# Two expert slots opened from nine token tiles, slot 0 started in the front, and the slot list built in three pieces

## The diff under test

The rows of slots 0 and 1 come from the first nine token tiles (blocks 0 and 1 and one tile of block 2), counted apart from the twelve; their scatters have a semaphore of their own. Slots 2 to 4 are listed from the rest of the twelve tiles. The list of the first five slots is longer by some steps for it. The weights are no longer loaded ahead of the rows. All four engines' orders of the front are new; among the rest, the totals for the first five slots (`tot_2`) stand behind `U_3`, where they stood ahead of `PT0_3`. Slot 0's turn, its copy and its up-projections are tokens of the front (`turn_0`, `x0`, `up0_0`, `up1_0`), behind `rka_3`, the totals (`sum_3`) and `gex_3`; the 14 and 3 fillers behind `rka_3` are gone, the three fillers ahead of it are ten (`late_10`), and eight (`late_8`) stand between slot 0's turn and its up-projections. The list of the other 19 slots is built in three pieces, behind the products of slots 0, 1 and 2. The diff, cut (declarations, column widths, the constant input and the middle of the two lists are left out; of the engines' orders it shows the ends, where the change acts; the operations of the list of 19 slots are the old ones, only divided):

```diff
+OPEN_TILES = 2 * TILES + 1
+OPEN = -(-(OPEN_TILES * P * TOPK - EXPERTS * (2 * P - 1)) // (2 * P))
 LISTED = TOKENS * TOPK // P + EXPERTS - 1 - 2 * HEAD
...
-WARM_FIRST, WARM_LAST, WARM_END = 5, 14, 22
+WARM_FIRST, WARM_END = 5, 22
...
-PT1_1 tx_3 ttA_3 U_1 kmE_3 ttB_3 n1T_2 Z_1 rkb_0 rka_0 RF_1 nl_2 S0_2 S1_2 fo_1 ttC_3 rkb_1 ttE_3 late_2 PT0_2
-PT1_2 ttD_3 U_2 late_2 RF_2 rka_1 Z_2 late_6 fo_2 late_2 n1T_3 late_4 S0_3 S1_3 rkb_2 rka_2 tot_2 late_4 PT0_3
-PT1_3 U_3 late_2 RF_3 Z_3 nl_3 late_3 fo_3 rkb_3 late_3 rka_3""".split()
...
+fo_0 PT0_1 ttC_3 ttD_3 PT1_1 ttA_3 ttB_3 U_1 nl_1 RF_1 Z_1 rkb_0 rka_0 S0_2 late_2 fo_1 nl_2 n1T_3 PT0_2 PT1_2
+late_2 S0_3 U_2 rkb_1 rka_1 late_2 RF_2 Z_2 nl_3 S1_3 fo_2 PT0_3 late_7 PT1_3 rkb_2 rka_2 U_3 tot_2 RF_3 Z_3
+late_6 fo_3 rkb_3 late_10 rka_3 sum_3 turn_0 late_8 up0_0 up1_0""".split()
...
-st1_3 nb2_1 gsh_1 mv1_3 ve1_3 gt_1 pos_1 mix_2 nb1_3 lga_2 t2_2 st2_2 mv2_2 ve2_2 top_2 oh_2 nb2_2 gsh_2 mx0_3
-mx1_3 pos_2 nm0_3 nr1_3 gt_2 heads_2 mix_3 nls_3 lga_3 top_3 oh_3 t2_3 st2_3 mv2_3 ve2_3 pos_3 gsh_3 n2_3 gt_3""".split()
...
+ve2_1 top_1 nls_2 gsh_1 mx0_3 nb2_1 oh_1 gt_1 nm0_3 pos_1 nls_3 mix_2 mx1_3 t2_2 st2_2 mv2_2 ve2_2 nr1_3 lga_2
+top_2 oh_2 gsh_2 pos_2 gt_2 nb2_2 heads_2 mix_3 t2_3 lga_3 st2_3 mv2_3 ve2_3 top_3 oh_3 gsh_3 pos_3 gt_3 n2_3""".split()
...
-ttok_2 q_1 tz_0 ex0_1 ex1_1 nm1_1 pe0_1 pe1_1 n1_2 ue_1 gex_0 n2_0 k_2 q_2 trf_1 tz_1 ex0_2 ex1_2 nm1_2 pe0_2
-pe1_2 ttok_3 ue_2 gex_1 n2_1 trf_2 tz_2 n1_3 k_3 q_3 n2_2 ex0_3 ex1_3 gex_2 nm1_3 pe0_3 pe1_3 ue_3 trf_3 tz_3
-gex_3""".split()
...
+n1_2 ue_0 ex0_1 ex1_1 k_2 q_2 tz_0 trf_0 nm1_1 ex1_2 pe0_1 pe1_1 ttok_3 ue_1 gex_0 n2_0 trf_1 tz_1 n1_3 ex0_2
+nm1_2 k_3 q_3 pe0_2 pe1_2 gex_1 ex0_3 ue_2 n2_1 trf_2 tz_2 ex1_3 nm1_3 pe0_3 pe1_3 gex_2 ue_3 n2_2 trf_3 tz_3
+gex_3 x0_0""".split()
...
-                e = sp.value_load(table[0:1, 1, s:s + 1], min_val=0, max_val=EXPERTS - 1)
+            def expert_of(s):
+                return sp.value_load(table[0:1, 1, s:s + 1], min_val=0, max_val=EXPERTS - 1)
+
+            def row_of(s):
+                return sp.value_load(table[0:1, 0, s:s + 1], min_val=0, max_val=(XS_TILES - 2) * P)
+
+            def load_weights(s, e=None):
+                e = expert_of(s) if e is None else e
                 sp.dma_start(wbuf[:, s % WRING, :], wall[bass.ds(e, 1)].rearrange("e p c -> (e p) c")).then_inc(w_in[s % WRING], 16)
 
-            def load_rows(s):
+            def load_rows(s, row=None):
                 if s >= XRING:
                     sp.wait_ge(ys_out[(s - XRING) % YRING], ys_landed(s - XRING))
-                row = sp.value_load(table[0:1, 0, s:s + 1], min_val=0, max_val=(XS_TILES - 2) * P)
+                row = row_of(s) if row is None else row
                 if s == 0:
-                    sp.wait_ge(S["scattered"], 16 * HEAD_BLOCKS * TILES * TOPK)
+                    sp.wait_ge(S["scattered_open"], 16 * OPEN_TILES * TOPK)
+                if s == OPEN:
+                    sp.wait_ge(S["scattered"], 16 * (HEAD_BLOCKS * TILES - OPEN_TILES) * TOPK)
                 if s == HEAD:
                     sp.wait_ge(S["scattered_last"], 16 * (BLOCKS - HEAD_BLOCKS) * TILES * TOPK)
                 held = parts(s)
                              xs[bass.ds(row, held * P)].rearrange("(p a) c -> p (a c)", a=held)).then_inc(xsl_in[s % XRING], 16)
 
             sp.wait_ge(S["table"], 2)
-            for s in range(FIRST_WEIGHTS):
+            expert, row = expert_of(0), row_of(0)
+            load_rows(0, row)
+            load_weights(0, expert)
+            for s in range(1, HEAD):
+                if s != OPEN:
+                    load_rows(s)
                 load_weights(s)
-            for s in range(HEAD):
-                load_rows(s)
-                if FIRST_WEIGHTS + s < HEAD:
-                    load_weights(FIRST_WEIGHTS + s)
+                if s == OPEN:
+                    load_rows(s)
             sp.wait_ge(S["table"], 4)
...
                         pool.wait_ge(S["fill_in"], 16 * FILLS)
+                    group = "scattered_last" if n >= HEAD_BLOCKS else "scattered" if n * TILES + t >= OPEN_TILES else "scattered_open"
                     for k in range(TOPK):
                         j = t * TOPK + k
                         g.indirect_dma_start(xs, bass.IndirectOffsetOnAxis(ap=pos[:, n, j:j + 1], axis=0),
-                                             xrow[:, n, t, k, :], None).then_inc(S["scattered" if n < HEAD_BLOCKS else "scattered_last"], 16)
+                                             xrow[:, n, t, k, :], None).then_inc(S[group], 16)
                 else:
...
+                if name == "x0":
+                    take_x(0)
+                elif name == "hidr":
...
-            take_x(0)
...
             def list_heads():
-                dve.wait_ge(S["moved_zero"], 2)
+                dve.wait_ge(S["moved_zero"], 4)
                 dve.wait_ge(S["head_totals"], 1)
-                have = bank[0][0:1, 0:EXPERTS].rearrange("p (e j) -> p e j", j=1).to_broadcast([1, EXPERTS, HEAD_PAIRS])
-                v.tensor_tensor(full[:], have, cols["heads"][0:1].rearrange("p (e j) -> p e j", e=EXPERTS), ALU.is_ge).then_inc(S["head_step"], 1)
+                have = bank[0][0:1, 0:2 * EXPERTS].rearrange("p (e j) -> p e j", j=1).to_broadcast([1, 2 * EXPERTS, HEAD_PAIRS])
+                v.tensor_tensor(full[:], have, cols["heads"][0:1].rearrange("p (e j) -> p e j", e=2 * EXPERTS), ALU.is_ge).then_inc(S["head_step"], 1)
                 dve.wait_ge(S["head_step"], 1)
                 v.tensor_reduce(full_of[:], full[:], AX_X, ALU.add).then_inc(S["head_step"], 1)
                 dve.wait_ge(S["head_step"], 2)
-                v.tensor_tensor_scan(full_upto[:], cols["one16"][0:1, 0:EXPERTS], full_of[:], 0.0, ALU.mult, ALU.add).then_inc(S["head_step"], 1)
+                v.tensor_tensor_scan(open_full[:], cols["one16"][0:1, 0:EXPERTS], full_of[:, 0:EXPERTS], 0.0, ALU.mult, ALU.add).then_inc(S["head_step"], 1)
                 dve.wait_ge(S["head_step"], 3)
-                v.tensor_scalar_min(head_upto[:, 1:EXPERTS + 1], full_upto[:], float(HEAD)).then_inc(S["head_step"], 1)
+                v.tensor_scalar_min(open_upto[:, 1:EXPERTS + 1], open_full[:], float(OPEN)).then_inc(S["head_step"], 1)
...
+                v.tensor_scalar(head_over[:], head_sum[:, 1], float(EXPERTS), -float(EXPERTS), ALU.is_ge, ALU.mult).then_inc(S["head_step"], 1)
+                dve.wait_ge(S["head_step"], 16)
+                v.tensor_tensor(table[:, 1, 0:HEAD], head_over[:], head_sum[:, 1], ALU.add).then_inc(S["table"], 1)
+                dve.wait_ge(S["head_step"], 15)
                 v.tensor_reduce(head_sum[:, 0], head_passed_x[:], AX_X, ALU.add).then_inc(S["head_step"], 1)
-                dve.wait_ge(S["head_step"], 10)
+                v.tensor_tensor(head_all[:], head_of[:, 0:EXPERTS], head_of[:, EXPERTS:2 * EXPERTS], ALU.add).then_inc(S["head_step"], 1)
+                dve.wait_ge(S["head_step"], 17)
                 v.scalar_tensor_tensor(table[:, 0, 0:HEAD], cols["slots"][0:1, 0:HEAD], 2.0 * P, head_sum[:, 0], ALU.mult, ALU.add).then_inc(S["table"], 1)
+                dve.wait_ge(S["head_step"], 18)
+                v.tensor_scalar_mul(moved[:, 0:EXPERTS], head_all[:], 2.0 * P).then_inc(S["moved"], 1)
...
+            def list_1():
+                dve.wait_ge(S["over"], 1)
+                v.tensor_reduce(pairs_of[:], over[:].rearrange("p e (j two) -> p e j two", two=2)[:, :, :, 1], AX_X, ALU.add).then_inc(S["pairs_of"], 1)
...
+                v.tensor_scalar_mul(entries[:, 0], left_of[:], 2.0).then_inc(S["entries"], 1)
+            def list_2():
+                dve.wait_ge(S["entries"], 2)
+                every = entries[:].rearrange("p h e -> p (h e)")
+                v.tensor_tensor_scan(upto[:], cols["one16"][0:1], every, 0.0, ALU.mult, ALU.add).then_inc(S["upto"], 1)
...
+                v.tensor_tensor(passed[:], by_stretch(upto[:]), first[:].rearrange("p (s m) -> p s m", m=1).to_broadcast([1, LISTED_SLOTS, 2 * EXPERTS]),
+                                ALU.is_le).then_inc(S["passed"], 1)
+            def list_3():
+                dve.wait_ge(S["passed"], 1)
+                v.tensor_tensor(passed_x[:, 1], passed[:], by_stretch(cols["next_e"][0:1]), ALU.mult).then_inc(S["passed_x"], 1)
...
+                v.tensor_tensor(table[:, 0, HEAD:SLOTS], first_row[:], s_sum[:, 0], ALU.add).then_inc(S["table"], 1)
...
                     if i == 0 and parts(s) == 1:
                         gate(s - 2)
+                if s < 3:
+                    (list_1, list_2, list_3)[s]()
                 if s >= 2 and parts(s) == 2:
...
+                if name in ("turn", "up0", "up1"):
+                    slot0(name)
...
                 elif name == "tot":
                     pe.wait_ge(S["tpD"], BLOCKS)
-                    for m in range(HEAD_BLOCKS):
+                    pe.wait_ge(S["both"], HEAD_BLOCKS)
```

(144 more changed lines are left out.)

70 lines of the change are left out of this document (24 added, 46 removed).

## What the kernel has to compute

```python
x = x + involution(group_norm(x))        # 3x3 kernel per pixel, made from x by two 1x1 convolutions
t = tokens(x)                            # 8 sequences of 256 tokens, 64 channels: 2048 tokens
t = t + gated_attention(layernorm(t))    # softmax over 256 keys; r*x + f*z with sigmoid, sigmoid, tanh
h = layernorm(t)
probs = softmax(h @ router_w.T)          # 8 experts
w, idx = top_k(probs, 2); w = w / (w.sum() + 1e-9)
y_e = (silu(h @ w1[e].T) * (h @ w3[e].T)) @ w2[e].T     # hidden width 682
t = t + sum over the two experts of w_e * y_e
return images(t)
```

## The kernel as it stood

| | |
|---|---|
| median of three runs | 238.8 us (237.98 to 240.2) |
| the profiled execution's own time | 240.15 us |
| its span in the trace | 238.4 us |
| TensorE busy (matmul) | 190.7 us, 80% |
| VectorE busy | 113.3 us, 48% |
| ScalarE busy | 113.2 us, 47% |
| GpSimd busy | 81.9 us, 34% |
| DMA moved | 25.82 MB, mean 108 GB/s |
| mean granted TensorE clock | 0.913 |

### One profiled run, no edit

How to read it: one execution, slowest core, us unless ns; L and a number is a source line. 1 busy time by engine, 2 the same in 40 slices (tenths; PEclk the granted TensorE clock), 3 DMA queues, 4 the chain that set the end, 5 groups by cost and what they waited for, 6 DMA issues and landing times.

```text
span 238.4 us, 4603 instructions
## 1 busy us (share of the span) xinstructions
PE 190.7 (80%) x1548; PEld 136.3 (57%) x1553; DVE 113.3 (48%) x442; ACT 113.2 (47%) x310; POOL 81.9 (34%) x91
## 2 busy tenths in 40 slices
PE   7799999996398203887769998889989877999893
PEld 3486867765135101345647666767766657888652
DVE  2655565867337600169345445444454542555400
ACT  2005576984286400305256566555656623566402
POOL 5011011137448671014703333343433363222410
PEclk9958999999589755799799999999999995899999
DMA  6993000000000065720660425444363255440035
GB/s 158 421 324 122 4 0 0 4 6 28 14 7 23 23 181 157 199 58 13 176 176 22 120 67 187 121 135 125 118 213 112 65 190 176 143 141 14 11 98 180
DMA packets 11647, 25.82 MB, mean 108 GB/s; under 512 B 3382, under 2 KB 6582, under 8 KB 11496
## 3 DMA queue, kind: packets, MB, share of 16 engines
q1 hardware_dynamic: 9352, 23.16, 31.7%
q0 software_dynamic: 2272, 2.36, 3.0%
HBM read 22.63 MB, written 7.55 MB: 127 GB/s over the span
## 4 chain that ended last, share of the span: by engine, by line
PE 59%; ACT 14%; another core or an unknown queue 8%; issue 7%; DVE 5%; DMA 4%; POOL 1%; SPq 1%; POOLq 0%; DVEq 0%; ACTq 0%
PE bank L953 15%; PE bank L969 12%; PE bank L954 9%; PE bank L810 3%; PE bank L840 3%; ACT n L377 3%; PE bank L856 2%; PE bank L873 2%; PE bank L934 2%; DMA yfin<-ys 2%; PE bank L985 2%; ACT probT L399 1%; ACT xrow L377 1%; PE bank L937 1%
## 5 line engine op out<-in xcount | busy, mean ns | idle before, releaser
L953 PE MATMUL bank<-xT,wbuf 64*128 64x256 f32 (+2 forms) x288 | 60.4, 350 | 12.0 <-issue 8.6
L954 PE MATMUL bank<-xT,wbuf 64*128 64x256 f32 (+2 forms) x288 | 63.6, 359 | 0.0
L733 DVE TENSOR_TENSOR hbuf<-hbuf,bank 128x256 f32<-128x256 f32 (+2 forms) x72 | 37.0, 515 | 54.8 <-ACT hbuf L451 27.0
L351 POOL DMA_INDIRECT ys<-yrow,xsl x39 | 37.4, 960 | 71.1 <-DVE yrow L724 66.2
L953 PEld LDWEIGHTS bank<-xT,wbuf 64*128 64x128 f32 x288 | 48.1, 200 | 20.9 <-issue 20.7
L954 PEld LDWEIGHTS bank<-xT,wbuf 64*128 64x128 f32 x288 | 47.3, 198 | 0.0
L451 ACT ACTIVATE hbuf<-bank 128x512 f32<-128x512 f32 (+1 forms) x48 | 24.8, 518 | 31.3 <-PE bank L954 26.2
L339 POOL DMA_INDIRECT xs<-xrow,pos x32 | 31.3, 978 | 20.3 <-issue 8.9
L969 PE MATMUL bank<-hbuf,wbuf 128*64 128x256 f32 (+1 forms) x288 | 30.8, 350 | 0.0
L329 POOL TENSOR_TENSOR ln_rs<-ln_ve,minus_half 128x4 f32<-128x4 f32 x8 | 8.2, 1026 | 46.2 <-DVE ln_ve L539 46.2
L756 PE MATMUL bank<-busy 128*128 128x512 bf16 x78 | 21.9, 412 | 2.0 <-DVE busy L665 1.5
(11 more groups left out here) (160 smaller groups left out, 284.7 us busy)
## 6 DMA issues: line engine op xcount, KB each, us to landing
wbuf<-in_wall SPq DMA_DIRECT2D x24, 576.0 KB
xs<-in_fill SPq DMA_DIRECT2D x4, 1138.5 KB, 11.9
yfin<-ys SPq DMA_DIRECT2D x4, 256.0 KB, 3.9
xsl<-xs SPq DMA_DIRECT2D x15, 66.0 KB
ys<-yrow,xsl POOLq DMA_INDIRECT x39
xin<-in_x SPq DMA_DIRECT2D x4, 128.0 KB, 3.3
xs<-xrow,pos POOLq DMA_INDIRECT x32
out<-y_out SPq DMA_DIRECT2D x4, 128.0 KB, 2.2
```

The source lines that it names most:

```text
L351: g.indirect_dma_start(ys, bass.IndirectOffsetOnAxis(ap=dest, axis=0), yrow[:, s % YRING, a, :], None).then_inc(ys_out[s % YRING], 16)
L733: last = v.tensor_tensor(hbuf[:, q % HRING, 0:wide2], hbuf[:, q % HRING, 0:wide2], bank[PAIRS_UP + i][:, 0:wide2], ALU.mult)
L953: t.matmul(bank[i][:, to], wbuf[0:C, s % WRING, col:col + P], xT[0:C, s % 2, low], start=True, stop=True)
L954: last = t.matmul(bank[PAIRS_UP + i][:, to], wbuf[C:P, s % WRING, col:col + P], xT[C:P, s % 2, high], start=True, stop=True)
```

## On the chip

The kernel now needs 3.5% less time.

The kernel after takes 233.31 us (median of ten runs, 228.12 to 237.38) against 239.11 us of the kernel before (ten runs, 236.27 to 242.16) on the same chip; the ratio is 0.965, 95% interval 0.957 to 0.974. The forecast was 233.5 us. The profiled executions, 230.14 us after and 240.15 us before, differ by more than the medians, because the one of after is 3.2 us shorter than its median and the one of before 1.0 us longer; gains read from the two traces are to be taken with some four microseconds of play.

A forecast was written before the change was run, and what follows sets the result against it. The prediction took a chain hopping between engines (block 3's softmax, gating and ranks, then slot 0) as the bound. It summed 238.8 - 4.2 - 2.4 = 232.2, plus 1.3 back, to 233.5 us, range 228.0 to 240.0.

The forecast's parts named there:

- The long wait at block 3's copy: ScalarE's copy of block 3's transposed probabilities: if weight loads stretched its 8.31 us wait, moving them takes 4.2 us off.
- Slots 0 to 2 come 5 us earlier: Behind block 3's ranks: whole list no longer before first product, fewer fillers; slot 2 near 118 instead of 123.32.
- The late list makes slot 5 wait: Slot 5's rows land near 135; wanted at 133, it starts near 136, so 2.4 us of the 5 stay.
- 1.3 us come back: Last term of the sum, 232.2 to 233.5 us: the moved weight loads may stretch a later wait.

## Looking back

### Why the gain was as large as forecast, and not for the reasons given

The main cause of the gain is the new order of the front's four lists. On one chip, the old kernel with only the new orders took 226.62 us against 233.62, and the whole change with its slot list in one piece 223.87; the whole change with the old orders put back took 234.43, 1.008 of before (0.999 to 1.017). By its ratio, measured on another chip, the whole change brings 3.5%. The new order copies block 3's tokens at 44.8 us, and not at 63.3 behind block 2's probability copies, which were stalled themselves, so all of block 3's attention comes about 20 us earlier (its last product starts at 72.7, not 93.5). Of these 20.8 us, 18.5 are there at the token copy; how much of the rest hangs on the scatters isn't shown. Its transposes then fall at the end of a gap between GpSimd's scatters. Before, they fell under a row of sixteen scatters, one every 1.27 us from 69.4 to 90.7 us, and while such a row runs TensorE's results reach their readers up to 12 us late: block 3's two probability copies waited 8.31 and 3.71 us there, and the last wait ended at 92.7.

*The long wait at block 3's copy is made by weight loads, and halves when they move behind U_3, block 3's attention product: 4.2 us.* This is the step that failed. The move alone was worth 1.1% (ratio 0.989, 0.982 to 0.996), some 2.6 us. The wait didn't vanish but went to the next two readers, 10.46 and 7.84 us, and both were over before the first weight load was issued at 89.17. With the old orders and later loads the copies waited 5.31 and 4.36 us with no weight load in the trace yet. The two waits of 4.09 and 8.31 us differed for another reason than the loads that ran beside one of them: the first lay under a row of eight scatters (51.1 to 62.2 us), the second in the row of sixteen. That an overlap in time was taken for a cause is the error.

*Slots 0 to 2 come 5 us earlier, since the list of 19 isn't before the first product and 17 fillers give way to 8.* The trace has slot 0 at 90.5 where the two steps together put it near 104, and slot 2 at 111.7 where they put it near 114. Little of that is from the slots' own part: with the new orders alone, slot 1 starts at 104.4, with the whole change at 104.8. Slot 0 does start 7 us earlier for being in the front (90.5 against 97.65), and loses all of it at its first silu, which waits 7.04 us for matmuls that the trace shows as done. A row of twelve scatters runs from 85.4 to 100.4, and the waits end at 102.6. With block 3's eight scatters held back until slot 0's products, that wait was 0 and slot 1 started 4.4 us after slot 0 instead of 14.2; the delay returned at slots 2 and 3, under the scatters' new place, and the ratio was 0.964 (0.960 to 0.967). Without 31 of the fillers the long wait (7.16 us) stood at slot 0's third silu, and slot 1 came 13.6 us after slot 0. By slot 5 the rest of the change has cost time: with the new orders alone it starts at 123.8, with the whole change at 129.7 (traces of two chips, which agree within 0.6 us in the front).

*The late list makes slot 5 wait: wanted at 133, started at 136, 3 us.* This held. Slots 2 to 5 take 18.0 us with the list in three pieces and 15.0 with it in one, as before; the trace shows 2.23 us of it as the wait for slot 5's rows. A list in one piece in front of slot 0's products doesn't lose the 3 us at slots 0 and 1 (slot 0 to slot 5 took 36.0 us, and 39.2 with the pieces), but its ratio of the whole time, 0.972 (0.959 to 0.986), can't be told from 0.965.

*1.3 us come back, because the moved loads may stretch a later wait.* The giveback was mis-sized, no row had shown a size for it, and it is not from the loads. The step from slot 0 to slot 1 alone took 14.2 us where 5.0 was counted, so 9 us came back there, under the scatters.

That the forecast of 233.5 us stands so near the 233.31 measured is luck: two errors cancel in the main. The front's gain was put at 5.6 us at slot 0, where it was 18.9; what comes back in slots 0 and 1 was put at 1.3, where it was 9. Slot 2 was so put near 114 and came at 111.7. And the two numbers are nearer than the gains are: 5.3 us were forecast, and a ratio of 0.965 is some 8 of 238.8. What failed in reading was to cost the new lists by one token moved in them: the earlier copy of block 3's tokens stands in the same diff, and was passed over as if only the ends of the lists acted.

Three things stay open. How rows of scatters delay TensorE's results inside the chip, no run shows. Whether block 3's scatters behind slot 0's products gain time isn't settled: the ratio, 0.964, is that of the whole change on another chip, but slot 5 starts at 123.7 and not at 129.7 in the trace. Nor was it tried whether the scatters placed where TensorE's results have no reader in a hurry would bring the 9 us in.

The Trainium skill (SBUF — State Buffer, SBUF: two separate sides) states that a DMA can't be slowed by a compute operation, and the other way round. Here TensorE's results came 7.04 us late beside block 3's scatters, and slot 0's silu started without a wait once these stood elsewhere. Whether the delay arises in SBUF at all no run here shows, so this doesn't contradict the sentence.

### What to carry to other kernels

Where the profile blames a wait for a TensorE result on something remote, look first at what GpSimd issues in that stretch, and read the matmul rows there as issue times. A wait that shares its stretch with a transfer isn't yet caused by it: move the one alone and see whether the wait goes away or only to the next reader. When a diff replaces whole orders, follow one block's first step (here the copy of its tokens) through old and new before costing the ends of the lists.

### What the runs showed of the hardware

- TensorE's results reached ScalarE and VectorE up to 12 us behind the recorded end of their matmuls while GpSimd ran long rows of indirect scatters, one every 1.27 us. The last delay ended 1.3 to 2.2 us after the row's last scatter: 90.7 and 92.7 us before, 100.4 and 102.6 after, 99.9 and 101.8 with the new orders alone, 101.4 and 102.7 without the fillers. Elsewhere most steps of the semaphore are within 0.03 us of the recorded end. Not every result in such a row is late: with the totals moved alone, both probability copies passed 10 us into a row of sixteen with 0.58 us of wait.
- Held back by 5 us (from 90.6 to 95.5), block 3's eight scatters took the delay with them, from slot 0 (7.04 us to none) to slots 2 and 3 (4.16 us at the longest).
- The idle time that the delay makes can cost a second time. TensorE was granted 0.54 of its clock between 80 and 92 us before, while it mostly stood waiting (0.63 us busy), and 0.50, the 1.2 GHz level, between 101 and 107 us after, where slot 1's first products run behind the wait. Without 31 fillers the mean granted clock was 0.895, and 0.940 with them. The time was 0.986 of before without them and 0.965 with them, but on two chips, so the price of the fillers' clock isn't shown.
